# Another issue order for GpSimd's indirect DMAs in a routed feed-forward stage

### Which function is being tuned?

```python
scores = jax.nn.softmax(logits, axis=-1)
top1_idx = jnp.argmax(scores, axis=-1)
top1_score = jnp.max(scores, axis=-1)
for e in range(E):                              # E = 8, D = 256, F = 1024
    h = jax.nn.silu(jnp.einsum('btd,df->btf', xn, W1[e]) + b1[e])
    ye = jnp.einsum('btf,fd->btd', h, W2[e]) + b2[e]
    out = jnp.where((top1_idx == e)[..., None], ye, out)
return out * top1_score[..., None]
...
x = x + ffn(_layernorm(x), ...)
```

### Which lines change?

Pool's loop goes by unit. The rows and scores of the first two units are issued at the start. From then on, during unit u, the rows and score of the first tile of unit u + 2 are issued after the second first-layer chunk of unit u, and those of its second tile after the last chunk. The writes of unit u - 1 follow, each when its tile is finished. The bodies of the three issuing functions are as they were.

```diff
-SCORE_LAG = 4
...
-            for t in range(FFN_TILES + XS_BUFFERS):
-                if t < FFN_TILES:
+            for u in range(2):
+                for t in unit_tiles(u):
                     gather_rows(t)
-                if t == SCORE_LAG:
-                    pool.wait_ge(score_spilled, 16)
-                if SCORE_LAG <= t < FFN_TILES + SCORE_LAG:
-                    gather_score(t - SCORE_LAG)
-                if t == XS_BUFFERS:
+            pool.wait_ge(score_spilled, 16)
+            for u in range(2):
+                for t in unit_tiles(u):
+                    gather_score(t)
+            for u in range(UNITS_FFN):
+                if u + 2 < UNITS_FFN:
+
+                    for t, g in zip(unit_tiles(u + 2), (unit_chunks(u)[1], unit_chunks(u)[-1])):
+                        pool.wait_ge(h_ready, g + 1)
+                        gather_rows(t)
+                        gather_score(t)
+                if u == 1:
                     pool.wait_ge(route, R_SCATTER)
-                if t >= XS_BUFFERS:
-                    scatter(t - XS_BUFFERS)
+                if u > 0:
+                    for t in unit_tiles(u - 1):
+                        scatter(t)
+            for t in unit_tiles(UNITS_FFN - 1):
+                scatter(t)
```

### What does the profiler show before the change?

One profiled execution on the slowest core, in us unless ns is written; L12 is line 12 of the kernel. 1 busy time (PEld: TensorE's weight loads), 2 busy tenths in 40 slices (PEclk: granted clock), 3 DMA queues, 4 the chain that ended last, 5 costly groups with the idle time before them and its releaser, 6 DMA issues.

```text
span 872.2 us, 27918 instructions
## 1 busy us (share of the span) xinstructions
PE 781.0 (90%) x8480; PEld 554.7 (64%) x8480; DVE 565.9 (65%) x1823; ACT 435.5 (50%) x1032; POOL 523.5 (60%) x753
## 2 busy tenths in 40 slices
PE   5799999999999999999999999981698988987894
PEld 4466666666666666666666666550577867776683
DVE  4667777777777777777777777638354545554352
ACT  3266666666666666666666666540323323322231
POOL 5676677677766777777677677561535435445311
PEclk9899999999999999999999999995799999999798
DMA  5776577667766876788678767605312222222110
GB/s 164 201 182 187 162 199 202 184 170 198 208 166 181 198 218 182 205 211 226 167 209 217 209 186 191 176 13 214 109 47 80 65 62 80 63 66 86 39 31 8
DMA packets 103239, 129.94 MB, mean 149 GB/s; under 512 B 12973, under 2 KB 89799, under 8 KB 102664
## 3 DMA queue, kind: packets, MB, share of 16 engines
q1 hardware_dynamic: 96744, 115.98, 49.5%
q0 software_dynamic: 5600, 12.87, 4.8%
q10 hardware_dynamic: 832, 0.27, 0.2%
HBM read 93.94 MB, written 36.06 MB: 149 GB/s over the span
## 4 chain that ended last, share of the span: by engine, by line
PE 88%; issue 5%; DVE 3%; DMA 1%; ACT 1%; ACTq 0%; POOL 0%; POOLq 0%; DVEq 0%
PE ps L1474 12%; PE ps L1454 11%; PE ps L1244 10%; PE ps L1209 10%; PE ps L1203 9%; PE ps L1260 8%; PE ps L1274 8%; PE ps L1183 5%; PE ps L1295 4%; PE ps L1323 4%; PE ps L1309 2%; PE ps L1298 1%; PE ps L1439 1%; PE ps L1194 1%; PE ps L1316 1%
## 5 line engine op out<-in xcount | busy, mean ns | idle before, releaser
L912 ACT ACTIVATE arena_b<-ps 128x448 f32<-128x448 f32 (+1 forms) x384 | 193.9, 540 | 120.4 <-PE ps L1203 87.7
L1643 DVE CUSTOM_DVE_ANT_0 arena_w<-ps,arena_w 112x375 bf16<-112x375 f32 x256 | 140.3, 548 | 78.6 <-PE ps L1183 73.8
L1070 ACT ACTIVATE arena_b<-ps,b_sb 128x256 f32<-128x256 f32 (+1 forms) x168 | 61.8, 439 | 164.0 <-PE ps L1454 103.6
L1643 DVE CUSTOM_DVE_ANT_0 arena_b<-ps,arena_w 112x375 bf16<-112x375 f32 x256 | 139.9, 546 | 0.0
L1209 PE MATMUL ps<-arena_b,arena_w 128*128 128x448 bf16 x384 | 131.6, 357 | 0.4 <-DVE arena_b L1654 0.4
L1203 PE MATMUL ps<-arena_b 128*128 128x224 f16 x768 | 131.9, 260 | 0.0
L1474 PE MATMUL ps<-arena_w,arena_b 128*128 x840 | 108.8, 284 | 24.7 <-issue 23.6
L1474 PEld LDWEIGHTS ps<-arena_w,arena_b 128*128 128x128 f16 x840 | 83.9, 101 | 46.2 <-issue 33.5
L1454 PE MATMUL ps<-arena_b,w_parts 128*128 128x256 f16 (+1 forms) x1008 | 107.2, 258 | 3.3 <-issue 3.2
L833 POOL DMA_INDIRECT arena_b<-rows,arena_b x35 | 37.3, 1066 | 108.1 <-DVE arena_b L1885 85.3
L1866 DVE TENSOR_SCALAR arena_b<-arena_b 128x512 f16<-128x512 f32 x70 | 31.1, 445 | 107.0 <-ACT arena_b L1070 88.5
(11 more groups left out here) (204 smaller groups left out, 1290.6 us busy)
## 6 DMA issues: line engine op xcount, KB each, us to landing
arena_b<-k_spill SPq DMA_DIRECT2D x128, 192.0 KB, 3.9
arena_b<-in_L_ffn_W SPq DMA_DIRECT2D x64, 256.0 KB, 4.6
arena_b<-q_spill SPq DMA_DIRECT2D x128, 112.0 KB, 4.3
k_spill<-arena_b SPq DMA_DIRECT2D x32, 384.0 KB, 2.5
arena_b<-in_ctx SPq DMA_DIRECT2D x32, 375.0 KB, 5.0
arena_w<-in_x SPq DMA_DIRECT2D x64, 112.0 KB, 4.7
q_spill<-arena_w SPq DMA_DIRECT2D x32, 224.0 KB, 2.1
rows<-arena_w SPq DMA_DIRECT2D x32, 224.0 KB, 2.3
```

The costliest lines, as they stand in the source:

```text
L912: nc.scalar.activation(probsT[u % PROB_BUFFERS][0:n], scoreT_bank[c][0:n, 0:QUAD * T], ACT.Exp, scale=1.0 / SCALE_SCORES).then_inc(probs_r ...
L1070: last = nc.scalar.activation(h_act[g % H_BANKS][:, i * n:(i + 1) * n], ps[:, 1 + g % H_BANKS, i * n:(i + 1) * n], ACT.Silu, bias=b1_sb[:, ...
L1643: nc.vector.tensor_tensor_reduce(out=masked_scores[r % 2], in0=shared_bank[r][0:T, 0:S], in1=mask_bias, scale=-1.0, scalar=3.4e38, op0=ALU ...
```

### What were the times without the change?

| | |
|---|---|
| Time, median of 3 (lowest, highest) | 835.3 us (835.16, 835.85) |
| Span of the profiled execution | 872.2 us |
| Busy: PE, DVE, POOL, ACT | 90%, 65%, 60%, 50% |
| Chain that ended last: PE, issue, DVE | 88%, 5%, 3% |
| Indirect DMAs on Pool: rows, scores, writes | 35 each |
| Mean granted TensorE clock | 0.959 |

### Faster or slower?

New time over old: 1.003, so close to no change.

The changed kernel takes 836.6 us (median of 9 runs, 835.83 to 838.22) against 835.2 us before (median of 9 runs, 832.95 to 835.85). The medians differ by 1.4 us and the means by 2.2 us (836.8 against 834.6). The ratio of the runs is 1.003, 95% interval 1.002 to 1.004, so the changed kernel is slower by 1.7 to 3.3 us. The span of the profiled execution is 834.1 us, where the one shown of before had 872.2 us.

What follows compares the result with a forecast made beforehand. The prediction took TensorE to set the end in the feed-forward stage. From 835.3 us it took 3 us for real gaps recovered and added 1.2 us of waits for rows, giving 833.5 us, range 819 to 838.

Steps and rivals of the forecast that it cites:

- Most of the idle time on the second-layer line, 23.6 us in 35 gaps, belongs to the profiled execution: TensorE's second-layer matmuls: most gaps taken as profiler-only, since the profiled span of 872.2 us exceeded the measured time by 36.9 us.
- Some 3 us of the gaps are real, and the change recovers them: TensorE's second-layer matmuls: a small part of the idle gaps counted as real and saved, -3 us.
- If crowding of Pool's DMAs causes the gaps, up to 28 us could go: Second-layer matmuls: splitting Pool's bursts of six DMAs could save up to about 2 us in each of 14 double units.
- Single units wait about 0.7 us in two of four tight places, +1.2 us: Single-tile units: a 4.63 us gather against near 4.2 us of available time makes TensorE wait, +1.2 us in all.
- Double units have near 6.8 us and do not wait: Two-tile units: near 6.8 us available for fetching the next rows, so no TensorE wait.
- The first and last DMAs stand where they stood: Feed-forward stage: the change leaves the first and last DMAs in place; no term in the sum.
- The strongest way: Feed-forward stage: gaps exist only under the profiler and all four tight units wait 0.7 us, 838.1 us; slower by over 0.2%: 0.25.

### Why was the prediction wrong?

The main cause of the measured outcome: the change fetches the rows of the third unit (tiles 4 and 5) during the first unit, and that is too late. TensorE waited 0.36 + 2.11 = 2.47 us for them, against a measured loss of 1.7 to 3.3 us (ratio 1.003, 1.002 to 1.004). With these gathers moved to the start the changed kernel took 834.2 us against 833.6 us before, a ratio of 1.0008 (0.9995 to 1.0022). With these gathers made late in the old order, and what stood behind them on Pool with them, it took 836.7 us, 3.1 us more.

The prediction was 833.5 us, faster. Its steps:

- *Most of the idle time on the second-layer line, 23.6 us in 35 gaps, belongs to the profiled execution.* Held, and for all of it as far as the runs show. A second profile of the unchanged kernel had the same bursts of Pool's DMAs and no gaps, and its span was 832.0 us instead of 872.2 us. The reason given, that the gaps are as large as the excess of span over time (36.9 us), was loose: TensorE's idle time grew by 25.4 us, and another 12.3 us was longer busy time, with a granted clock of 0.67 behind one of the pauses where it was 1.00 ahead of it.
- *Some 3 us of the gaps are real, and the change recovers them.* This failed. No row supported the 3 us; it was a hedge written as a term, and it set the sign of the forecast. It measured 0: from the first second-layer matmul to the end, the unchanged kernel took 201.81 us and the changed one 201.89 us. Without this term the sum would have been 836.5 us, next to the measured 836.6 us, but by luck: its 1.2 us of waits stood in the single units, where there were none.
- *If crowding of Pool's DMAs causes the gaps, up to 28 us could go.* The condition was not borne out. The second profile showed six DMAs back to back beside 48 second-layer matmuls that ran in 5.40 us without a break, and in a pause of the gapped execution VectorE stood still too. What made the gaps in the one execution is not settled: no run showed them again, so nothing could be varied.
- *Single units wait about 0.7 us in two of four tight places, +1.2 us.* It measured 0. The estimate of the time available, near 4.2 us, was right: in four single units of the changed kernel 4.12 to 4.22 us passed from the start of the gather to the transposes that use it. What was too large is the 4.63 us taken for the gather, read from the first one of all. That one took 3.97 to 5.26 us in the five traces, but the gathers of these four units landed 3.8, 3.8, 3.8 and 4.0 us after their start, so they were in time by 0.2 to 0.4 us. The first of them:

```profile
781.15 1.05 POOL L832 DMA_INDIRECT arena_b<-rows,arena_b  x1 [1.16 <-PE ps L1463]
...
785.37 0.41 PE L1448 MATMUL ps<-ident,arena_b 128*128 128x128 f32 x2
```

- *Double units have near 6.8 us and do not wait.* This is the step that missed the outcome. It holds once the second-layer matmuls of the unit before (unit u - 1, 5.40 us) stand between the last first-layer chunk of unit u and the first chunk of unit u + 1. In the first unit there is no earlier unit, so TensorE goes straight from its chunks to the next unit's first chunk. In the changed kernel 48 first-layer matmuls (12 to a chunk) run from 619.38 to 625.08 us, and at once the transposes of tile 4 are due. Its gather had started at 621.94 us and needed 3.50 us: 0.36 us of wait. The gather of tile 5, which waits for the last chunk of the first unit and stands behind a score gather, started at 624.57 us and needed 3.42 us: 2.11 us of wait.
- *The first and last DMAs stand where they stood.* This failed at the start. The old loop issued the rows of eight tiles at the start, the new one those of four. In the second profile of the unchanged kernel the gathers of tiles 4 and 5 started at 613.00 and 615.61 us, and the transposes of that unit came at 625.81 us, without a wait.
- *Where the time would end on the other side.* The strongest way was put down as waits in four single units, 838.1 us. The place was wrong, though the kind of cost, a fetch too little ahead, was right.

On reading the issue of such a DMA, the Trainium skill helps. Its page "Perfetto Trace Analysis", section "DMA Instruction — SWDGE (GPSIMD)", says that the end of such an instruction in a profile is when the last descriptor is written, not when the data has moved. The trace agrees that the data comes later: each of the two late row gathers is shown 1.00 us long, and its data was used 3.50 and 3.42 us after its start.

The page "DMA: Bandwidth & Descriptors" of the Trainium skill, section "Anatomy of one DMA — SWDGE (gpsimd) path", gives 2.0 us plus bytes over 436 GB/s for one such DMA. For 128 rows of 2 KB that makes an estimate of 2.6 us, and 2.0 us for a score gather. In the second profile of the unchanged kernel the median from issue to landing was 3.6 us for rows and 3.0 us for scores, 1.0 us more in both. In the changed kernel it was 3.5 and 2.6 us, 0.9 and 0.6 us more. The measurement decides, and with 2.6 us the wait would have been underrated.

### What carries over to other kernels?

A prefetch that is tied to the consumer's progress ("two units ahead") must be checked where the pipeline fills: there the work that covers the latency in the steady state is missing, and here two late fetches cost 2.47 us, with nothing gained elsewhere. If the time between two points of a stage is the same in both kernels, as 201.8 us was here, look ahead of it.

Before gaps in a profile are priced, set its span beside the measured time. Here the span was 36.9 us longer than the measured time, where the other profiled executions had spans 1.7 to 1.8 us shorter than their times. Gaps in such an execution are worth nothing in a forecast until a second profile shows them.

### What did the runs show of the hardware?

One profiled execution of the unchanged kernel had 23.6 us of idle time on TensorE in 35 gaps, and another none, with the same kernel and the same bursts of Pool's DMAs. The two spans were 872.2 and 832.0 us. The 840 second-layer matmuls were also busy longer in the first, 108.8 against 95.0 us.

A row gather behind a wait on TensorE's progress starts some time after that wait is over. In the changed kernel's chain, Pool's sequencer (POOLq) moved on at 621.18 us, and the DMA instruction for tile 4 began at 621.94 us. The chain (start us, us, what):

```profile
621.18 0.03 POOLq L832
621.21 0.52 issue
621.72 0.03 POOLq L840
621.75 0.19 issue
621.94 1.00 POOL arena_b L832
...
624.57 3.38 DMA arena_b<-rows,arena_b
```

So the fetch of tile 4 paid some 0.8 us before its instruction, and the fetch of tile 5 3.4 us from its start to the landing of its data.
